# Seventy-six unread products in nineteen places of TensorE's program, in a fused decoder layer

### What does this kernel compute?

```python
h = rms_norm(x, g_pre)
a = sigmoid(bit_linear(h, w_a) + decay_bias)
v = sigmoid(bit_linear(h, w_i)) * bit_linear(h, w_v)
rec = chunked_scan(a, sqrt(clip(1 - a*a, 1e-8)) * v)
ffn = bit_linear(silu(bit_linear(rms_norm(rec, g_post), w_gate)), w_down)
x = layernorm(x + (x + rec + ffn))
Q, K, V = rope(x @ Wq.T + bq), rope(ctx @ Wk.T + bk), ctx @ Wv.T + bv
x = layernorm(x + softmax(Q K.T * scale + mask) V @ Wo.T + bo)
x = layernorm(x + signs2(relu2(signs1(relu2(signs0([x, -x]))))))
```

### Which lines change?

Nineteen steps `w:h0` to `w:h18` are added to TensorE's program. Each is four bf16 products of a 128x128 block of `w_iva` with 512 columns of it, written over each other into `bankC[1]` (steps 0 to 8) or `bankC[0]` (9 to 18); nothing reads them. In TensorE's program steps 0 to 2 stand ahead of `rqT` of the first group, 3 to 5 ahead of its `sqT0`, 6 to 8 ahead of its `x1T`; then, in the second group, 9 ahead of `aT`, 10 ahead of `iv1`, 11 ahead of `ivT`; 12 ahead of the first group's `score0`, 13 ahead of its `score4`, 14 and 15 ahead of the second group's `rqT`, 16 ahead of the first group's `max`, 17 and 18 ahead of the second group's `sqT0`. The other times of the tables are written with a third decimal.

```diff
+IDLE_WORK = 19
...
+    w:bias P87.08 V99.846 | w:h0 P64.314 | w:h1 P64.314 | w:h2 P64.314 | w:h3 P71.698 | w:h4 P71.698 | w:h5 P71.699
+    w:h6 P77.569 | w:h7 P77.569 | w:h8 P77.569 | w:h9 P91.238 | w:h10 P93.364 | w:h11 P94.757 | w:h12 P100.593
+    w:h13 P116.954 | w:h14 P117.752 | w:h15 P117.752 | w:h16 P123.137 | w:h17 P125.136 | w:h18 P125.136
...
+            def idle_work(i):
+
+
+                early = AT[f"w:h{i}"]["PE"] < AT["w:bias"]["PE"]
+                pe.wait_ge(iva_s, 3)
+                if early:
+                    pe.wait_ge(bcol_s, 1)
+                else:
+                    pe.wait_ge(bvT_s, 1)
+                for _ in range(4):
+                    pe.matmul(bankC[early][:, :], w_iva[:, 0, 0:P], w_iva[:, 0, 0:512], start=True, stop=True)
+
...
+            for i in range(IDLE_WORK):
+                steps[f"w:h{i}"] = lambda g, i=i: idle_work(i)
```

More of the change, by code:

```diff
@@ L52 @@
 TIMES = """
[L53 to L76, removed]
+    w:s V-478.885 P-418.899 | w:m V-233.307 A-335.779 P-239.795 | w:a V-140.224 | w:iv V-8.921
+    w:g1 V-131.735 P-3.439 | w:g2 V-12.532 A-10.393 P12.849 | w:gate V35.164 | w:down V39.115 | w:bv P73.774 A78.318
@@ new lines @@
+    w:bias P87.08 V99.846 | w:h0 P64.314 | w:h1 P64.314 | w:h2 P64.314 | w:h3 P71.698 | w:h4 P71.698 | w:h5 P71.699
+    w:h6 P77.569 | w:h7 P77.569 | w:h8 P77.569 | w:h9 P91.238 | w:h10 P93.364 | w:h11 P94.757 | w:h12 P100.593
+    w:h13 P116.954 | w:h14 P117.752 | w:h15 P117.752 | w:h16 P123.137 | w:h17 P125.136 | w:h18 P125.136
+    w:mask V80.097 S-74.707 | w:sgn V47.885 | w:k0 V71.858 | w:k2 V54.664 | w:k1.0 A51.043 | w:k1.1 A57.965
+    w:k1.2 A87.6 | w:k1.3 A116.074 | w:rope G22.673 P24.433 A0.453 | w:bqk P38.997 A49.939 | w:wk G37.274
@@ new lines @@
+    w:wq G43.007 | loadx S76.362 | loadc S85.33 | scale A0 G20.62 V21.314 | stat1 G31.465 | round V28.629
+    xqT P33.449 A34.047 | iv0 P38.189 A41.313 V43.734 | iv1 P39.929 A46.925 V43.24 | a P35.508 A35.665
+    aT P37.803 A38.454 | sq A47.643 | ivT P41.322 V48.516 | cum V49.573 | recur V50.514 | rec P52.46 A57.817 V51.667
+    max2 V51.747 | stat2 G72.59 | round2 V52.477 | rqT P64.317 A63.11 | gate0 P65.218 A67.729 V57.36
+    gate1 P66.62 A70.401 V58.316 | stat3 G80.109 | round3 V60.177 | sqT0 P71.701 A73.754 | sqT1 P71.783 A73.933
@@ new lines @@
+    down P73.351 V78.277 | bn V79.559 G96.729 | x1 V81.872 | kT P41.815 A55.224 | v P42.699 A66.697 | rotk G78.522
+    kp A71.591 V74.641 G94.003 | kput S76.904 | kget S87.55 | x1T P77.572 A79.344 | xb G126.963 | q P78.852 V84.168
+    rotq G122.521 V85.259 | qp A89.397 V90.436 | qput S119.749 | qget S125.361 | score0 P100.596 V104.682
+    score1 P106.211 V105.071 | score2 P107.053 V105.171 | score3 P111.4 V105.291 | score4 P116.957 V106.921
+    score5 P117.967 V108.754 | score6 P119.321 V108.954 | score7 P121.053 V109.882 | max P123.14 A126.409 V113.544
@@ new lines @@
+    maxrow S125.383 | exp0.0 P126.522 A128.774 | exp0.1 P127.104 A129.596 | pv0 P130.222 | exp1.0 P128.984 A129.715
+    exp1.1 P129.398 A132.199 | pv1 P131.689 A133.715 | exp2.0 P130.472 A132.274 | exp2.1 P131.229 A133.278
+    pv2 P135.49 | exp3.0 P132.11 A133.848 | exp3.1 P132.479 A138.092 | pv3 P138.928 A140.495
+    oTok P141.902 V143.367 | oT P144.478 A143.61 | wo P145.372 V144.912 | bn2 V148.174 G179.202 | x2 V154.132
+    x2T P148.463 A159.825 V156.326 | l0_0 P149.486 A160.121 V157.127 | l0_1 P150.733 A163.435 V157.834
@@ new lines @@
+    l0_2 P153.11 A163.67 V158.235 | l0_3 P159.042 A164.102 V158.468 | l1_0.0 P161.632 | l1_0.1 P162.942
+    l1_0.2 P164.695 | l1_0.3 P166.965 A170.178 V162.36 | l1_1.0 P168.045 | l1_1.1 P171.072 | l1_1.2 P171.654
+    l1_1.3 P175.484 A176.623 V164.962 | l1_2.0 P175.63 | l1_2.1 P176.137 | l1_2.2 P177.067
+    l1_2.3 P178.43 A185.69 V190.18 | l1_3.0 P178.457 | l1_3.1 P180.217 | l1_3.2 P180.779
+    l1_3.3 P182.805 A192.068 V194.208 | l2.0 P196.881 | l2.1 P200.517 | l2.2 P200.689 | l2.3 P200.977 V207.924
@@ L77 @@
+    bn3 V232.507 G281.884 | out A248.972 | store S279.543
 """
-BEGIN = [0, 53.44, 106.92, 160.36, 213.84, 267.29, 320.83, 374.34, 427.93, 481.39, 534.85, 588.3, 641.84, 695.28, 748.81, 802.31]
+BEGIN = [0, 53.438, 106.924, 160.356, 213.845, 267.294, 320.834, 374.337, 427.933, 481.391, 534.853, 588.302, 641.839, 695.279, 748.814, 802.313]
 ENGINES = ("PE", "ACT", "DVE", "POOL", "SP")
```

### What did one profiled run look like?

One profiled execution on the slowest core, in us unless ns is written; L12 is line 12 of the kernel. 1 busy time (PEld: TensorE's weight loads), 2 busy tenths in 40 slices (PEclk: granted clock), 3 DMA queues, 4 the chain that ended last, 5 costly groups with the idle time before them and its releaser, 6 DMA issues.

```text
span 920.3 us, 17624 instructions
## 1 busy us (share of the span) xinstructions
PE 814.1 (88%) x6731; PEld 640.9 (70%) x6762; DVE 671.1 (73%) x1265; ACT 538.4 (59%) x896; POOL 277.6 (30%) x473
## 2 busy tenths in 40 slices
PE   1655889999999999999999999999999999897966
PEld 1433568786878777787867777777878677775755
DVE  7756578695969687786959696878869596966332
ACT  2635665748484756757484847567574848372421
POOL 6441314142332405151423324051514233221001
PEclk9956799999999999999999999999999999999999
DMA  9023150606042241507051422415070513333000
GB/s 287 0 64 64 41 87 2 127 2 126 13 92 49 59 81 41 100 2 139 2 120 20 88 52 61 79 42 98 3 138 2 120 19 65 53 54 63 1 13 23
DMA packets 52513, 57.42 MB, mean 62 GB/s; under 512 B 7856, under 2 KB 48848, under 8 KB 49360
## 3 DMA queue, kind: packets, MB, share of 16 engines
q1 hardware_dynamic: 52432, 56.31, 30.0%
HBM read 39.24 MB, written 16.79 MB: 61 GB/s over the span
## 4 chain that ended last, share of the span: by engine, by line
PE 56%; DVE 22%; ACT 7%; DMA 6%; issue 5%; POOL 3%; SPq 0%; ACTq 0%; DVEq 0%; POOLq 0%
PE bankC L1067 15%; PE bankA L872 7%; PE slotB L990 6%; PE bankA L1003 6%; DVE nmax L1345 6%; PE bankA L937 6%; PE bankA L863 4%; DMA out<-x 4%; PE bankC L1052 4%; DVE h0l L1389 3%; PE bankC L1082 3%; PE slotB L971 2%; PE slotB L1022 2%; DVE st L1260 1%; DVE xg L1207 1%
## 5 line engine op out<-in xcount | busy, mean ns | idle before, releaser
L1067 PE MATMUL bankC<-h0h,w 128*128 128x256 f16 x1024 | 231.1, 272 | 6.6 <-DVE h0l L1389 6.6
L1067 PE MATMUL bankC<-h0l,w 128*128 128x256 f16 x1024 | 230.7, 272 | 0.0
L1345 DVE TENSOR_REDUCE nmax<-slotB 128x4 f32<-128x1024 f32 x128 | 154.1, 1218 | 8.0 <-PE slotB L971 7.0
L754 ACT ACTIVATE pr<-slotB 128x1024 f32<-128x1024 f32 x128 | 128.9, 1031 | 22.1 <-PE slotB L990 21.2
L1067 PEld LDWEIGHTS bankC<-h0h,w 128*128 128x128 f16 x1024 | 99.7, 97 | 22.5 <-issue 9.6
L1067 PEld LDWEIGHTS bankC<-h0l,w 128*128 128x128 f16 x1024 | 100.0, 98 | 11.5
L990 PE MATMUL slotB<-q_st,k_st 99*128 99x256 bf16 x512 | 78.4, 276 | 2.9 <-DMA q_st<-m_lo 2.2
L971 PE MATMUL slotB<-k_st,q_st 97*128 97x256 bf16 x512 | 76.7, 276 | 3.8 <-DVE nmax L1345 2.7
L651 ACT ACTIVATE rqT<-bankA,cst 128x512 bf16<-128x512 f32 x16 | 11.0, 687 | 111.8 <-PE bankA L863 111.8
L551 POOL TENSOR_SCALAR rstd<-mv 128x2 f32<-128x2 f32 x48 | 9.2, 191 | 219.5 <-DVE mv L1290 218.4
L779 ACT ACTIVATE h0h<-bankC 128x512 f16<-128x512 f32 x64 | 38.2, 597 | 60.9 <-PE bankC L1052 60.9
(11 more groups left out here) (204 smaller groups left out, 1805.0 us busy)
## 6 DMA issues: line engine op xcount, KB each, us to landing
k_st<-scr SPq DMA_DIRECT2D x96, 128.0 KB, 4.6
q_st<-scr SPq DMA_DIRECT2D x96, 128.0 KB, 4.4
scr<-kpart SPq DMA_DIRECT2D x16, 384.0 KB, 3.7
scr<-qpart SPq DMA_DIRECT2D x16, 384.0 KB, 2.8
x<-in_x SPq DMA_DIRECT2D x16, 256.0 KB, 2.9
cT<-in_ctxT SPq DMA_DIRECT2D x16, 256.0 KB, 3.9
out<-x SPq DMA_DIRECT2D x16, 256.0 KB, 4.1
pr<-in_k SPq DMA_DIRECT2D x1, 1024.0 KB, 9.6
```

The source lines that it names most:

```text
L754: act.activation(pr[i % 2][:, c, :, :].rearrange("p h s -> p (h s)"), slotB[ringB.slot(g, name)][:, :], ACT.Exp, scale=DH ** -0.5).then_in ...
L1067: ins = pe.matmul(bankC[ringC.slot(g, name)][:, e * T:(e + 1) * T], w_1[:, i // 2, (2 * m + e) * P:(2 * m + e + 1) * P], (h0h, h0l)[i % 2] ...
L1345: dve.tensor_reduce(nmax[:, hg * HG * NT + n:(hg + 1) * HG * NT:NT], slotB[ringB.slot(g, name)][:, :].rearrange("p (h s) -> p h s", s=S), ...
```

### How long did it take before?

| | |
|---|---|
| time, median of 3 runs | 923.17 us (923.05 to 923.18) |
| the profiled execution: time; span | 922.5 us; 920.3 us |
| TensorE (PE) busy | 814.1 us, 88% of the span |
| VectorE (DVE) busy | 671.1 us, 73% |
| ScalarE (ACT) busy | 538.4 us, 59% |
| GpSimd (POOL) busy | 277.6 us, 30% |
| chain that ended last, by engine | PE 56%, DVE 22%, ACT 7%, DMA 6% |
| mean granted TensorE clock | 0.969 |

### What was predicted before the run?

TensorE at full clock bounds the steady state; from about 40 to 110 us one latency chain does. Savings of 4.7, about half a microsecond and 2.5 us make 7.7 us: 915.5 us, range 911.5 to 920.5 us.

### What happened to the run time?

The kernel needs nearly the same time, 0.38% less.

| | before | after |
|---|---|---|
| median of 19 runs each | 923.28 us | 919.95 us |
| range of the runs | 921.02 to 926.85 us, and one of 1624.37 us | 915.59 to 926.09 us |
| ratio, with its 95% interval | | 0.9962 (0.9946 to 0.9979) |
| profiled execution: time; span | 922.5; 920.3 us | 921.82; 919.6 us |
| TensorE busy | 814.1 us | 827.0 us |

The kernel became faster by 0.38%, about 3.5 us (0.0038 x 923.28). The forecast was 7.7 us. (The nineteen steps stand in eleven places of TensorE's program, not in nineteen, as several stand directly behind each other.) The profiled execution after is one of the slower of its runs (921.82 us against the median 919.95), so its span alone says little. Its stages say more.

What follows compares the result with a forecast made beforehand.

Steps and rivals of the forecast that it cites:

- the sum: Up to 110 us: 4.7 us, about half a microsecond and 2.5 us, together 7.7 us saved.
- The added products fit the idle time and are off the chain: Ahead of `rqT`: three steps take under 3 us at full clock, fitting the idle 3.96 us.
- The pieces at half clock up to the queries save 5.2 us: Up to the first group's queries: 8.7 us of pieces save 4.7 us, smaller ones about half a microsecond more.
- 2.5 us more from there to 110 us: Second group: same kinds of pieces, but VectorE is busy 4.04 of 5 us, so 2.5 of some 4.7 us count.
- Behind the first two groups TensorE runs at full clock: In the steady state: TensorE is the bound, at full clock; no saving was counted there.
- The gain at the start reaches the end: After 110 us: TensorE is the bound, so the 7.7 us gained should move the end to 915.5 us.
- The forecast's strongest rival: Three early places: the clock still falls, each pushes the chain over a microsecond, 927 us; chance of slower 0.07.

Runs made afterwards that it cites:

- the old table: The nineteen steps with every other time in two decimals as before, so VectorE's order is that of before: 918.63 us, ratio 0.9940 to before.
- the clock at full speed: Ten more steps of the same four products added to the whole change, where TensorE was idle ahead of a clock fall: 919.09 us, ratio 0.9940 to before.
- the two traces with 29 steps: The whole change plus ten more steps, 919.09 us; and the same with VectorE's first-layer weight preparation moved behind the residual, 916.08 us.

### Why the gain came out at less than half of the forecast

The main cause of the measured gain is the one forecast: the nineteen steps of unread products keep TensorE's clock from standing at its lower level over much of the first two groups' chain. The mean granted clock was 0.981 to 0.989 in all 19 runs after, and 0.961 to 0.970 in the 45 runs of the kernel before made beside the experiments. In the profiled executions it was 0.50 from 45 to 65 us before, and the eight query products took 3.75 us; after, they took 1.97 us. With the nineteen steps taken out the time was 922.5 us, a ratio of 0.998 to before; with them and VectorE's old order it was 918.6 us, a ratio of 0.994. So the gain is the steps', but its size scatters between sets of runs: 0.2 to 0.3% against the kernel with the steps taken out, 0.6% with the old table. The Trainium skill, in "TensorE: Matmul & The Clock Gate", section "What's actually happening", says that the array's clock depends on how busy the engine has lately been; the trace agrees, in that the clock stayed at 1.00 from 43 to 51 us once products filled most of the idle 3.96 us.

The forecast was 7.7 us, and 3.5 us were measured. The step that failed is the sum: it took each product's full saving, 5.2 us up to the first group's queries, where 2.9 us came, because on the way to the residual of `down` VectorE had work that ended as late as the slow products did. Point by point, in the profiled execution of after:

- *The added products fit the idle time and are off the chain.* This held up to the queries. Twelve products took 3.9 us just ahead of `x1T`, partly at half clock, and the chain names them, but `x1T` began 0.79 us behind the start of VectorE's layer norm (58.45 to 59.24), as with the clock at full speed (59.20 to 59.99). It failed behind `score0`, where four took 1.71 us on the chain, but this cost little: from `score0` to the second group's queries it was 27.14 us, against 27.05 us with the clock at 1.00.
- *The pieces at half clock up to the queries save 5.2 us.* This step failed first, and was mis-sized most. Up to the end of the query products only 2.9 us were saved: 0.63 us ahead of `x1T` (21.21 to 20.58) and 2.24 us behind it (5.60 to 3.36). The 2.24 us are in part luck of this execution: with the same nineteen steps and the old table the query products came at half clock, and 0.11 us were saved there (5.60 to 5.49). The sum took each piece's full saving, as if nothing ran beside it. But VectorE's program has 3 us of weight preparation, and more, between the rounding and the residual of `down`; before, it ended at 56.44 us and the products of `down` at 56.47 us. Holding the clock at 1.00 all through still left `x1T` at 20.58 us behind the `rec` transposes. Moving the weight preparation alone left it at 21.21 us. Both together brought 19.24 us. That shows it: the products' saving was hidden by a second chain of almost equal length. Another 0.47 us went ahead of the rounding, where a short scaling on VectorE became longer (see the last section).
- *2.5 us more from there to 110 us.* From the end of the first group's query products to the start of the second group's it was 46.72 us before and 45.35 us after, 1.4 us less. Behind `score0` the full size came, 2.3 us (29.46 to 27.14). Ahead of it 1.3 us were given back: from the start of the queries' stores to `score0` it was 10.51 us before and 11.83 us after. The chains show it, before and then after:

```profile
72.84 2.74 DMA scr<-qpart
...
77.84 5.37 DMA q_st<-scr
```

```profile
68.98 3.80 DMA scr<-qpart
...
75.04 5.64 DMA q_st<-scr
```

  Before, the stores were asked for 7.6 us behind the first load of the keys (65.26 to 72.84), after only 5.0 us (63.95 to 68.98). In the three traces with 5.0 to 5.2 us they took 3.6 to 3.8 us, and in five of the six with 7 us or more 2.7 to 2.8 us. The sixth, in which only the weight preparation was moved, had 7.3 us and took 4.04 us. So the overlap with the loads of the keys is a likely cause, but not shown to be the only one; it was not tried by itself.
- *Behind the first two groups TensorE runs at full clock.* The forecast had nothing for this stretch. Up to the start of the second group's queries after was 4.24 us ahead, counted from the `rec` transposes; then the clock fell near 123 us, which it did not in the trace of before. The next eight key products took 3.37 us of the chain instead of 1.73, and up to `l1` 1.68 us were lost (24.41 to 26.09).
- *The gain at the start reaches the end.* The traces can't settle this. After was 2.18 us ahead (from the first group's recurrence) in the last layer of the fifteenth group and 0.09 us in that of the sixteenth, since the clock fell near 885 us. With the clock held in the beginning and no such fall at the end, the lead of 4.1 us was still 3.4 us in the last group. But the kernel with all steps taken out, whose stages took the time of before within 0.2 us, was 2.8 us ahead of before in the last group all the same. The steady state thus differs by about 3 us between two executions that begin alike.

So of the 7.7 us, 4.2 us came up to the second group's queries, about what full clock gives there (4.1 us), and 2.6 us were left at `l1` in this execution. The runs' 3.5 us have an interval of 1.9 to 5.0 us. The runs with the clock at 1.00 from 35 to 140 us and those with the old table both gained 5.5 us (0.6%).

The forecast's strongest rival, steps at half clock that push the chain and make the kernel slower (927 us), did not come true: the steps that ran at half clock behind `score0` cost about 0.1 us.

### What carries over to other kernels?

A piece of the chain that becomes faster saves its difference only if no other engine arrives at the next meeting point at the same time. The chain of waits shows one of them; before adding up savings, look at each meeting point for what the other engine's program did just before, and where there is no idle time in it, count nothing until a run shows it. Unread products can hold TensorE's clock through a latency-bound start. With the work moved that hides behind the slow products they gave 0.9% here, without the move 0.6% (the intervals overlap), and the move alone nothing. Look also for the wait that grows when the chain ahead of it shortens, as its idle time can drop the clock again. And where the clock falls in other places from one execution to the next, the stages of a single trace show a mechanism but not the size of a gain.

### What did the runs show that was not expected?

The clock does not follow the program alone. From 108 to 124 us of the trace after, the traces before and after have the same products and waits, after being 4.9 us earlier. Before, the clock stayed at 1.00; after, it fell at this work. In both, the longest wait there was 1.84 us. The windows with this work and the next eight key products on the chain, before and then after:

```profile
125.00:130.00 5.00, 3.48 (x22) 2.89 (x23) 3.84 (x11) 2.82 (x4) 0.89 (x2) 1.00 0.83 133
```

```profile
127.83 1.73 PE bankA L937 x8
```

```profile
120.00:125.00 5.00, 3.35 (x14) 2.67 (x15) 3.75 (x12) 2.95 (x4) 0.89 (x2) 0.78 0.77 132
```

```profile
123.02 3.37 PE bankA L942 x8
```

The added steps are not needed for this fall: it also stands in the trace without steps and with the weight preparation moved (0.77 from 125 to 130 us). It is missing before, with all steps taken out, and in the two traces with 29 steps, two of which stand there. And the same nineteen steps had the query products at full clock in one execution (1.97 us) and, with the old table, at half clock in another (3.75 us).

In part this goes with the spread of the times. Over the 19 runs after, the mean granted clock goes from 0.981 to 0.989. The four runs at 0.989 took 915.59 to 919.68 us (mean 917.6), the four at 0.981 took 921.82 to 926.09 us (mean 923.4). A difference of 0.008 is about 15 us less at half clock (an estimate, 0.008 x 2 x 918), and went with 5.7 us less time. In the 8 runs with the old table the two did not go together: 0.979 took 918.45 us and 0.989 took 919.75 us.

The granted clock is shown as 1.00 from 20 to 30 us before, but four transposes on the chain took 1.13 us at 23.94 us, against 0.66 us at 43.28 us after. At the start of a trace the duration of a known product tells more than the clock column.

A small part of the saving went to VectorE and GpSimd side by side. The short scaling of `sg`'s statistics took 0.17 us before and 0.64 us after. GpSimd's product `kt` ended at 50.36 us before, as the scaling began at 50.31 us; after, it ended at 49.42 us, and the scaling, begun at 48.80 us, ended with it at 49.44 us. Before and then after:

```profile
49.09 1.27 POOL L576 TENSOR_TENSOR kt<-kt 128x512 f32<-128x512 f32 x1
```

```profile
50.31 0.17 DVE L1272 TENSOR_SCALAR st<-st 128x2 f32<-128x2 f32 x1
```

```profile
48.16 1.26 POOL L581 TENSOR_TENSOR kt<-kt 128x512 f32<-128x512 f32 x1
```

```profile
48.80 0.64 DVE L1291 TENSOR_SCALAR st<-st 128x2 f32<-128x2 f32 x1
```

The Trainium skill, in "Advanced Engine Details and Errata", section "DVE Details", says that one of VectorE's two ports is shared with GpSimd; the trace fits that, and no run here isolates it.
